# End of relative attention: order of the router of the last batches and of the first shared-expert groups

## The edit

The tails of TensorE, ScalarE and VectorE are put in another order. The router's steps for batches 29, 30 and 31 and for chunks 14 and 15 come first; of the shared groups only 0 and 1 lie between them, and groups 2 to 7 follow in pairs. The factors of the layer norm of batches 30 and 31 (mean and inverse root, 17 operations of two columns for a batch) move from GpSimd to VectorE; `locate` of chunk 14 moves from VectorE to GpSimd, `locate` of chunk 15 stays on VectorE. The sigmoid of group 0 moves from the last slot of ScalarE into its tail. SyncE issues the second half of the shared groups' loads behind the last `turn_rows`.

```diff
@@ -1675,9 +1675,10 @@
                 repeat_queries(1, 1)
                 for b in range(B):
                     step(b, b % 2)
-                    if b >= B - 2:
-                        load_shared(b - (B - 2))
+                    if b == B - 2:
+                        load_shared(0)
                 turn_rows(B - 1, 1)
+                load_shared(1)
                 for b in range(B - LAG_X - 1, B):
                     keep_turned(b)
                 sp.wait_ge(rv_in, 16 * 2 * B)
@@ -1930,29 +1931,25 @@
                     turn_n(B - 1, 0)
                     project_out(B - 1, 0)
                     pe.wait_ge(ot_read, 2 * B)
-                    route(B, 1)
-                    shared_down(0)
+                    logits(B - 3)
+                    turn_x1(B - 2)
+                    pe.wait_ge(route_read, B - 1)
+                    count(NC1 - 2)
+                    logits(B - 2)
                     pe.wait_ge(h_ready, 2 * B - 1)
                     turn_n(B - 1, 1)
                     project_out(B - 1, 1)
+                    turn_x1(B - 1)
+                    logits(B - 1)
+                    shared_down(0)
+                    count(NC1 - 1)
                     shared_down(1)
                     shared_up(2)
-                    route(B, 3)
                     shared_up(3)
-                    route(B + 1, 1)
-                    shared_down(2)
-                    route(B + 1, 3)
-                    shared_up(4)
-                    shared_down(3)
-                    route(B + 2, 1)
-                    shared_up(5)
-                    shared_down(4)
-                    route(B + 3, 1)
-                    shared_up(6)
-                    shared_down(5)
-                    shared_up(7)
-                    shared_down(6)
-                    shared_down(7)
+                    for g in range(2, SG):
+                        shared_down(g)
+                        if g + 2 < SG:
+                            shared_up(g + 2)
 
                 run(slot, head, tail)
 
@@ -2102,8 +2099,6 @@
                         round_queries(b + 2, r, (1, 2, 3))
                     if u == 1:
                         route(b, u)
-                    if b == B - 1 and u == 3:
-                        shared_gate(0)
 
                 def head():
                     act.wait_ge(var_ready, 1)
@@ -2123,20 +2118,17 @@
                 def tail():
                     read_o(B - 1, 1)
                     read_n(B - 1, 0)
+                    shared_gate(0)
+                    read_odds(NC1 - 2)
+                    rows(B - 2)
+                    read_turned(B - 2)
+                    read_n(B - 1, 1)
                     shared_gate(1)
-                    read_n(B - 1, 1)
-                    route(B, 1)
-                    shared_gate(2)
-                    route(B, 3)
-                    route(B + 1, 0)
-                    shared_gate(3)
-                    route(B + 1, 1)
-                    route(B + 1, 3)
-                    shared_gate(4)
-                    shared_gate(5)
-                    route(B + 3, 0)
-                    shared_gate(6)
-                    shared_gate(7)
+                    rows(B - 1)
+                    read_turned(B - 1)
+                    read_odds(NC1 - 1)
+                    for g in range(2, SG):
+                        shared_gate(g)
 
                 run(slot, head, tail)
 
@@ -2234,10 +2226,12 @@
                     q = chunk_at(b, LAG_CHOOSE)
                     if q is not None:
                         locate(nc.gpsimd, pool, link, q)
-                    factors(b)
+                    if b < B - RB:
+                        factors(b)
                     half = b - LAG_CHOOSE
                     if half >= 0:
                         send(half // RB, range(2 * (half % RB), 2 * (half % RB) + 2), NU * (b + 2) + 2)
+                locate(nc.gpsimd, pool, link, NC1 - 2)
                 for q in range(NC1 - 2, NC1):
                     send(q)
 
@@ -2449,6 +2443,30 @@
 
                     link(nc.vector.tensor_reduce(chunk_sum[:], both[q % 2][:].rearrange("p t e -> p e t"), AX.X, ALU.add))
                     nc.vector.tensor_tensor(before[:], before[:], chunk_sum[:], ALU.add).then_inc(before_ready, 1)
+
+                def late_factors(b):
+
+                    j = b % 2
+                    mean_e, m2_e, mean_o, m2_o = (stats[:, 2 * b:2 * b + 2, k] for k in (1, 2, 4, 5))
+                    dve.wait_ge(stats_ready, 2 * b + 2)
+                    dve.wait_ge(rstd_ready, b)
+                    dve.wait_ge(rows_ready, b - 1)
+                    link(nc.vector.tensor_tensor(center[:], mean_e, mean_o, ALU.add))
+                    link(nc.vector.tensor_tensor(spread[:], mean_e, mean_o, ALU.subtract))
+                    link(nc.vector.scalar_tensor_tensor(spread[:], spread[:], 0.25, spread[:], ALU.mult, ALU.mult))
+                    link(nc.vector.tensor_tensor(var[:], m2_e, m2_o, ALU.add))
+                    link(nc.vector.tensor_scalar(var[:], var[:], 1.0 / D, EPS, ALU.mult, ALU.add))
+                    link(nc.vector.tensor_tensor(var[:], var[:], spread[:], ALU.add))
+
+                    link(nc.vector.tensor_scalar(root[:].bitcast(I32), var[:].bitcast(I32), -0.5, float(0x5f3759df),
+                                                 ALU.mult, ALU.add))
+                    for k in range(3):
+                        link(nc.vector.tensor_tensor(newton[:], root[:], root[:], ALU.mult))
+                        link(nc.vector.scalar_tensor_tensor(newton[:], newton[:], -0.5, var[:], ALU.mult, ALU.mult))
+                        link(nc.vector.scalar_tensor_tensor(root[:] if k < 2 else rstd1[j][:], newton[:], 1.5, root[:],
+                                                            ALU.add, ALU.mult))
+                    nc.vector.scalar_tensor_tensor(shift1[j][:], center[:], -0.5, rstd1[j][:], ALU.mult, ALU.mult)\
+                        .then_inc(rstd_ready, 1)
 
                 def shared_hidden(g):
                     j = g % 2
@@ -2553,39 +2571,36 @@
                     read_x(2)
 
                 def tail():
+                    late_factors(B - 2)
                     read_ot(B - 1, 1)
+                    best(B - 3)
+                    choose_first(NC1 - 2)
+                    choose_second(NC1 - 2)
                     add_out(B - 1, 0)
+                    combine(B - 1, 1)
+                    best(B - 2)
+                    weigh(NC1 - 2)
+                    places(NC1 - 2)
+                    scores(NC1 - 2)
+                    add_out(B - 1, 1)
+                    late_factors(B - 1)
                     shared_hidden(0)
-                    route(B, 1)
+                    accumulate(NC1 - 2)
+                    best(B - 1)
+                    choose_first(NC1 - 1)
+                    choose_second(NC1 - 1)
                     shared_hidden(1)
-                    combine(B - 1, 1)
+                    weigh(NC1 - 1)
+                    places(NC1 - 1)
+                    scores(NC1 - 1)
+                    locate(nc.vector, dve, link, NC1 - 1)
                     shared_add(0)
-                    add_out(B - 1, 1)
                     shared_add(1)
-                    route(B, 2)
-                    route(B, 3)
-                    shared_hidden(2)
-                    route(B + 1, 1)
-                    shared_add(2)
-                    shared_hidden(3)
-                    route(B + 1, 2)
-                    locate(nc.vector, dve, link, NC1 - 2)
-                    route(B + 1, 3)
-                    shared_add(3)
-                    route(B + 2, 1)
-                    route(B + 2, 2)
-                    route(B + 2, 3)
-                    shared_hidden(4)
-                    shared_add(4)
-                    shared_hidden(5)
-                    route(B + 3, 1)
-                    route(B + 3, 2)
-                    locate(nc.vector, dve, link, NC1 - 1)
-                    shared_add(5)
-                    shared_hidden(6)
-                    shared_add(6)
-                    shared_hidden(7)
-                    shared_add(7)
+                    for g in range(2, SG, 2):
+                        shared_hidden(g)
+                        shared_hidden(g + 1)
+                        shared_add(g)
+                        shared_add(g + 1)
 
                 run(slot, head, tail)
 
```

## The computation

```python
h = h + _L1_attn_ref(_layernorm(h), ...)      # out @ Wo + bo at its end
h = h + _L1_ffn_ref(_layernorm(h), ...)

def _L1_ffn_ref(x, gate_w, w1, w3, w2, sw1, sw3, sw2):
    xf = x.reshape(-1, d)
    scores = sigmoid(xf @ gate_w.T)
    top_scores, top_idx = top_k(scores, 2)
    top_scores = top_scores / (top_scores.sum(-1, keepdims=True) + 1e-20) * 2.5
    flat_e = top_idx.reshape(-1)
    x_pairs = repeat(xf, 2, axis=0)
    oh = one_hot(flat_e, 64)
    pos = take_along_axis(cumsum(oh, axis=0), flat_e[:, None], axis=1)[:, 0] - 1
    buf = zeros((64, 256, d)).at[flat_e, pos].set(x_pairs, mode='drop')
    h = silu(einsum('ecd,edh->ech', buf, w1)) * einsum('ecd,edh->ech', buf, w3)
    y = einsum('ech,ehd->ecd', h, w2)
    ...
    shared = silu(xf @ sw1) * (xf @ sw3) @ sw2
    return shared + routed
```

## Where the time went without the edit

| | before |
|---|---|
| time, median of 3 | 1942.51 us (1941.33 to 1942.63) |
| profiled execution, its own time | 1940.36 us |
| its span | 1938.3 us |
| busy: TensorE matmul | 1704.6 us (88%) |
| busy: VectorE | 1400.3 us (72%) |
| busy: ScalarE | 943.5 us (49%) |
| busy: GpSimd | 903.1 us (47%) |

### Its profile

How to read it: one execution, slowest core, us unless ns; L and a number is a source line. 1 busy time by engine, 2 the same in 40 slices (tenths; PEclk the granted TensorE clock), 3 DMA queues, 4 the chain that set the end, 5 groups by cost and what they waited for, 6 DMA issues and landing times. The chain is left out here.

```text
span 1938.3 us, 59178 instructions
## 1 busy us (share of the span) xinstructions
PE 1704.6 (88%) x21927; PEld 1410.4 (73%) x21927; DVE 1400.3 (72%) x3278; ACT 943.5 (49%) x2369; POOL 903.1 (47%) x1742
## 2 busy tenths in 40 slices
PE   5999999999979984997799999999999999767740
PEld 4888888888857763997588888888888888534420
DVE  6777777777758874765877888888888888643324
ACT  2111111111128761775677777777777777323320
POOL 3333333333302665666132455555555555647771
PEclk8999999999989995999899999999999999988875
DMA  8900000000031002223333343333433433345537
GB/s 299 160 0 0 0 0 0 0 0 0 0 110 75 25 31 57 68 72 98 96 58 64 73 79 78 76 74 80 85 77 78 81 76 78 95 133 156 155 94 269
DMA packets 312955, 147.80 MB, mean 76 GB/s; under 512 B 205142, under 2 KB 291572, under 8 KB 312308
## 3 DMA queue, kind: packets, MB, share of 16 engines
q1 hardware_dynamic: 300164, 118.58, 26.6%
q0 software_dynamic: 12544, 25.91, 4.1%
HBM read 72.23 MB, written 73.37 MB: 75 GB/s over the span
## 5 line engine op out<-in xcount | busy, mean ns | idle before, releaser
L2188 POOL DMA_INDIRECT x_slots<-rel_x,rel_at x128 | 126.6, 989 | 212.3 <-PE rel_s_ps L1735 188.2
L2336 DVE TENSOR_REDUCE rel_neg_max<-rel_s_ps 128x4 f32<-128x1020 f32 x128 | 156.0, 1219 | 72.3 <-PE rel_s_ps L1735 71.3
L535 PE MATMUL tok_main_ps<-tok_w_h,tok_feat_h 128*128 128x512 f32 x512 | 204.8, 400 | 1.0 <-DVE tok_feat_low L99 1.0
L1995 ACT ACTIVATE rel_e<-rel_s_ps,rel_neg_max 128x255 f32<-128x255 f32 x512 | 200.4, 479 | 9.1 <-DVE rel_neg_max L2336 6.2
L535 PE MATMUL tok_main_ps<-tok_w_h,tok_feat_l 128*128 128x512 f32 x512 | 200.1, 391 | 0.0
L535 PE MATMUL tok_main_ps<-tok_w_l,tok_feat_h 128*128 128x512 f32 x512 | 199.9, 390 | 0.0
L84 POOL TENSOR_TENSOR tok_q_pre<-tok_v_q,tok_v 128x128 f32 (+1 forms) x32 | 39.0, 1218 | 308.8 <-DVE tok_q L274 294.6
L1719 PE MATMUL rel_s_ps<-rel_k_h,rel_q_head_h 128*128 128x256 f32 x512 | 155.5, 304 | 0.0
L1756 PEld LDWEIGHTS rel_t_ps<-all_k_ident,rel_e 128*128 128x128 f32 x1024 | 110.1, 141 | 55.2 <-issue 53.7
L294 DVE TENSOR_TENSOR tok_prod<-tok_main_ps,tok_v 128x1024 f32<-128x1024 f32 x64 | 78.4, 1225 | 96.7 <-PE tok_main_ps L540 96.7
L1719 PE MATMUL rel_s_ps<-rel_k_h,rel_q_head_l 128*128 128x256 f32 x512 | 145.1, 283 | 0.0
(11 more groups left out here) (411 smaller groups left out, 4766.3 us busy)
## 6 DMA issues: line engine op xcount, KB each, us to landing
rel_q_rep<-q_rows SPq DMA_DIRECT2D x256, 64.0 KB, 2.4
o_rows<-rel_rv SPq DMA_DIRECT2D x256, 64.0 KB
x_slots<-early_zeros SPq DMA_DIRECT2D x16, 520.0 KB, 6.2
exp_x<-x_slots SPq DMA_DIRECT2D x32, 260.0 KB, 3.0
y_rows<-early_zeros SPq DMA_DIRECT2D x16, 512.0 KB, 5.7
final_y<-y_rows SPq DMA_DIRECT2D x16, 512.0 KB, 6.9
exp_x<-x_slots SPq DMA_DIRECT2D x72, 65.0 KB, 1.9
q_rows<-rel_qT SPq DMA_DIRECT2D x64, 64.0 KB, 2.0
```

What stands on the lines that cost most here:

```text
L535: nc.tensor.matmul(main_ps[s][:, cols], feat[fk][:, s, j, :], w_p[wk][:, j, cols], start=(j == 0 and (fk, wk) == (0, 0)), stop=False)
L1995: last = nc.scalar.activation(e[u % 2][:, n, 0:L], s_ps[u % 2][:, n, 0:L], ACT.Exp, bias=neg_max[u % 2][:, n:n + 1])
L2188: nc.gpsimd.indirect_dma_start(x1_slots[:], bass.IndirectOffsetOnAxis(ap=at[n][:, k, t:t + 1], axis=0), x1[n][:, t, k, :], None).then_inc( ...
L2336: nc.vector.tensor_reduce(neg_max[u % 2][:], s_ps[u % 2][:, :, 0:L], AX.X, ALU.max, negate=True)\
```

## A guess before measuring

VectorE's end was taken to bound the tail: chunk 15 located near 1696, then 27.5 us for groups 2 to 7, ending near 1723.5, 8.2 behind the old end. Forecast 1950.5 us, range 1946.0 to 1955.5.

## Measured

About level: a run takes 0.44% more time than it did.

The changed kernel takes 1950.96 us (median of 8, 1949.55 to 1951.77), the kernel before beside it 1942.07 us (median of 8, 1939.79 to 1945.56). The ratio is 1.0044, with a 95% interval of 1.0033 to 1.0055: slower by about 8.9 us. The profiled execution took 1950.09 us, its span is 1948.0 us.

What follows compares the result with a forecast made beforehand.

Steps and rivals of the forecast that it cites:

- The router's side: VectorE's tail up to locating chunk 15: 23 us of work stay, 28 with waits; GpSimd ends 8 us earlier.
- The groups' chain: Groups 2 to 7 after chunk 15: up(g+2) awaits addition of g, ahead of down(g+1); 8.8 us a pair, 26.3 in all.
- The terms that the prediction named for a pair: Up 1.95 us, down 1.05, addition 0.69, sigmoid 0.60, a group's products 1.4, latency 0.3; about 8.8 a pair.
- counter-case: Pairs overlap, VectorE's some 14 us of bare work is through by 1710; about 1938 us; chance of faster 0.06.
- The clock: Matmuls of groups 2 to 7 slowed as by the granted clock of 0.76: 27.5 us instead of 26.3.
- The sum: VectorE ends near 1723.5, 8.2 us behind the old end, and the next stage moves as a whole.
- The factors: 34 small operations come to VectorE ahead of locating chunk 15, about 7 us with their gaps.

## Looking back

### Why the prediction was right

The change made the kernel slower, by 8.9 us (1942.07 to 1950.96, ratio 1.0044, interval 1.0033 to 1.0055), and the prediction had said 1950.5 us, within 1946.0 to 1955.5. In what follows, the tail is the stretch from the end of VectorE's last operation in the attention's slots to the first weight load of the next stage. It is 49.2 us long before and 58.4 after. The locate is VectorE's computation of the row addresses of chunk 15, which GpSimd's last eight scatters wait for. A group of the shared expert goes through up (TensorE), sigmoid (ScalarE), two products (VectorE), down (TensorE) and addition (VectorE), and two groups make a pair.

**The main cause.** Before, most of the shared expert's groups stood between the steps of the router's chain, and the barrier waited for GpSimd's last scatter. The change brings the router's end 8.9 us forward and leaves six groups behind it, with only about 10 us of GpSimd's scatters beside them: VectorE's last addition ends 28.1 us after the locate, and the barrier waits for it, 17.8 us after the last scatter. With these six groups left out the kernel took 1931.3 us, 10 below the unchanged kernel's 1941.2 beside it (ratio 0.9950, interval 0.9935 to 0.9965), and the tail was 18.3 us shorter. So these groups, where they stand, turn a gain of about 10 us into a loss of about 9. That run leaves their work out altogether; it doesn't show that a gain of 10 us could be had with it.

**The router's side: right.** The prediction counted VectorE's operations that stay ahead of the locate and added waits: 28 us for the whole, and GpSimd 8 us earlier than before. Measured: the locate ends 28.6 us into the tail, and GpSimd's last scatter comes 8.9 us earlier. VectorE worked 22.6 us of the 28.6, against the 23 counted.

**The groups' chain: right in mechanism, and near in its terms.** The prediction said that up of group g+2 waits for the addition of group g and, standing ahead of down of g+1 in TensorE's program, holds that one back too, so that a pair takes 8.8 us. The trace has 8.49, with VectorE idle for 3.03 us ahead of the addition of groups 3 and 5. The terms that the prediction named for a pair add up to 8.3, and to 8.6 with its 0.3 of latency, so its 8.8 holds 0.2 that no term gives; and its 1.95 for up is 1.99 in the row it was read from. With only TensorE's order changed, both downs ahead of both ups, that wait is 0.65 us, a pair takes 6.73, and the tail is 3.6 us shorter (the kernel's ratio to before 1.0019, interval 1.0010 to 1.0028). The Trainium skill says of the order in "PSUM — Partial Sum Buffer", section "Engine vs sequencer instructions", that matmuls start and complete in program order. The trace agrees: down of group 3 had its input at 1708.24 and began at 1710.78, directly behind the up ahead of it.

What the prediction did not say is how the loss divides. TensorE's order is 3.6 us of the 18.3 that the groups cost. The other 14.7 stay with the order mended, and no run divides them. The trace shows in them VectorE's own work, 13.1 us from the locate to the last addition where the prediction had estimated some 14, waits between the steps of a group, and slow matmuls at the start. The prediction's counter-case was that the pairs overlap and VectorE is through by 1710. It failed by more than that one order: even with the order mended, VectorE's last addition came 24.3 us behind the locate. The likely reason is that up, sigmoid, products, down and addition of a group follow one another and only two groups are under way, as there are two sets of PSUM buffers; a run with more buffers was not made.

**The clock: a term that was mis-sized, and made up for elsewhere.** The prediction added 1.2 us because matmuls would be slowed as by the old mean granted clock of 0.76. That mean was a mixture: in the old trace the clock was 1.00 from the locate to 1711 and 0.50 from there to the barrier, so its rows for up and down were taken at the full level. In the new trace the granted clock fell to 0.50, the 1.2 GHz level, at 1674.5, after 3 us in which TensorE was busy for 1.3, and rose at 1705.2, when TensorE had worked without a break since 1699.77. In the 30 us from 1675 to 1705 TensorE was busy for 15.3. So group 2 began at the low level: its up took 3.79 us, from its start to that of the sigmoid, instead of 1.99, and the first addition of the six groups ended 9.8 us behind the locate where the prediction had 7.5. By this the clock's term is nearer 2 us than 1.2: it can be put at up to 2.3, and 1.8 of them are this up alone. All four traces with the router first kept 0.50 until at least 5 us behind the locate; in the two with the old order it was back at 1.00 by 1680.3 and 1684.5 and changed several times more. In the sum the pairs, 0.6 us shorter together than foretold, made up for part of it: 9.8 + 2 x 8.49 + 1.3 = 28.1, where the prediction had 27.5. The Trainium skill, in "TensorE: Matmul & The Clock Gate", Part 1, gives 1.2 GHz as the clock of an idle or cold array. The trace agrees in the level.

**The sum.** The prediction had the tail 8.2 us longer, and it is 9.2: 0.1 more up to the locate, 0.6 more for the groups, and 0.3 more from the last operation to the next stage's first load, 1.63 us where it had been 1.33, which the prediction took as unchanged.

**The factors: no part of the loss.** The prediction put 7 us on VectorE for the 34 small operations of the layer norm's factors that came from GpSimd and counted them on the router's path, without a rival in which they are what costs the time. They took 7.1 us. Two runs show that they are not the loss. With them back on GpSimd, in the new order, the kernel took 1951.9 us, no faster, and the tail was 2.8 us longer: GpSimd needs 6.0 us for a batch's factors where VectorE needs 3.6, and VectorE waited for them. With them alone on VectorE, in the old order, it took 1939.6 us, the same as before (ratio 0.9993, interval 0.9984 to 1.0003).

**What stays open.** The times and the tails don't move quite together: with TensorE's order mended the tail is 5.6 us longer than before and the kernel 1.9 to 5.4 us slower; with the factors alone on VectorE, 1.0 longer and by the interval 0.6 us slower at most. The unchanged kernel's own runs spread by 6 us (1938.16 to 1944.01). The part behind the tail was 221.6 us before and 218.8 to 220.2 in all the others, the one in the old order too. Of this, 1.4 us are a single step: SyncE's second weight load took 1.83 us to issue before and 0.43 after, but 1.78 with TensorE's order mended, so it doesn't go with the order; why is not known. How much the move of `locate` of chunk 14 to GpSimd gave by itself was not tried, nor were the later loads and the moved sigmoid of group 0.

### What to carry to other kernels

Moving filler work out of a dependent chain brings the chain's end forward, but the filler must then fit beside what follows the chain, here ten microseconds of scatters. Compare the filler's own length, with its waits, with that, before moving all of it. Price the filler by its cycle over the engines, not by its busy time on one engine; here 13 us of VectorE's work took 28. In a cycle with two buffers, look for a place where an engine's program puts an instruction that waits for a late step ahead of one whose input is ready; mending one such place gave 3.6 us here. And a mean clock over a stretch can hide two levels: read the clock at the moment of the work to be priced.

### What the runs showed of the hardware

From the last instruction of the block to the first weight load of the next one it took 1.33 to 1.34 us where GpSimd's scatter was last (before, with the factors alone on VectorE, and with groups 2 to 7 left out), and 1.62 to 1.63 us where VectorE's addition was last (after, with TensorE's order changed, and with the factors back on GpSimd).

In these chains of two-column operations VectorE starts one every 0.20 us (most of them busy for 0.16), GpSimd one every 0.27 (busy 0.19 to 0.20). As written with `scalar_tensor_tensor`, VectorE also needs 17 operations for a batch where GpSimd's version has 22; hence 3.6 against 6.0 us.

The first of the eight scatters of chunk 14 is followed by a gap of 1.42 us instead of 0.30 in all three traces in which GpSimd had computed the addresses just before and the factors were on VectorE (after, at 1689.15, with groups 2 to 7 left out, and with TensorE's order changed), and by 1.73 with the factors back on GpSimd. Where VectorE had computed them the gap is 0.50 to 0.51 (before, and with the factors alone on VectorE). The profile names nothing as its cause. The first scatter of chunk 15, located by VectorE in every run, is followed by 0.30.
